# NF4 quantizer of a fused two-layer transformer: two bounds per accumulation, scaled to 8-bit whole numbers on GpSimd

### Which function is being tuned?

```python
def nf4_quant_dequant(w):
    flat = w.reshape(-1, 64)
    absmax = jnp.max(jnp.abs(flat), axis=1, keepdims=True)
    normalized = flat / jnp.where(absmax == 0, 1.0, absmax)
    bounds = (NF4_CODE[:-1] + NF4_CODE[1:]) * 0.5          # 16 codes, 15 bounds
    idx = jnp.searchsorted(bounds, normalized)
    return (NF4_CODE[idx] * absmax).reshape(w.shape)

x = layernorm(x + attn0(x));  x = layernorm(x + ternary_ffn(x))
x = layernorm(x + attn1(x))
gate = x @ nf4(w1).T;  up = x @ nf4(w2).T
x = layernorm(x + (silu(gate) * up) @ nf4(w3).T)
```

### What does the change do?

The accumulator starts from the bound nearest to zero (one saturating Relu, one min-and-add on VectorE), and the other fourteen bounds are taken in seven pairs. For a pair, GpSimd maps the normalized stripe with a tensor_scalar to an 8-bit unsigned whole number (0 on one side of both bounds, 1 between them, 2 or more beyond); ScalarE turns it by a scaled, biased Relu into the height of the pair in f32; VectorE adds or subtracts that with a plain tensor_tensor. A stripe thus takes 8 steps instead of 15, of which 7 have a GpSimd scaling. The steps are spread evenly: ten stripes over tiles 2 to 63 of the first FFN, none in the second attention, two in the second FFN's tiles up to 15. GpSimd issues the scalings of a tile after the low half of the tile before it; a stripe is rescaled after the low half of the tile that follows its last step, and its transposes start in the tile after that, between gate and up instead of after up. Some buffers lie elsewhere, and the loads of maxima for w3 come earlier.

```diff
-SHARE0 = [2, 1, 2, 2, 1, 1, 2, 2, 2, 2, 3, 2, 2, 2, 2, 2]
-FIRST = 3
-SECOND = 11
-
-SHARE_A = [5, 3, 3, 3]
-SHARE1 = [3, 3, 0, 0, 0] + [3] * 15
-
-W3_AT = {5: 0, 11: 1, 16: 2, 21: 3}
...
+ONE = 8
+
+
+
+
+PAIRS = [(0, 1), (2, 3), (4, 5), (6, 7), (9, 10), (11, 12), (13, 14)]
+NQ = 1 + len(PAIRS)
+
+
+def pair(q):
+
+    i, j = PAIRS[q - 1]
+    bi, bj, hi, hj = (float(v) for v in (BOUNDS[i], BOUNDS[j], STEPS[i], STEPS[j]))
+    s = 1.0 / (bj - bi)
+    if i < ONE:
+        return s, 0.5 - s * bi, -hi, hi + hj, -1
+    return -s, 0.5 + s * bj, -hj, hi + hj, 1
...
+STRIPES0 = 10
+CUM0 = [max(0, NQ * STRIPES0 * (n - 2) // (N0 - 3)) for n in range(N0)]
+CUM1 = [NQ * STRIPES0 + min(2 * NQ, max(0, 2 * NQ * (n - 3) // 12)) for n in range(N1)]
+
+
+def steps_at(phase, n):
+
+    cum, before = ((CUM0, 0), (CUM1, NQ * STRIPES0))[phase]
+    return range(cum[n - 1] if n else before, cum[n])
+
+
+def tile_of(m):
+
+    phase = int(m >= NQ * STRIPES0)
+    return phase, next(n for n, c in enumerate((CUM0, CUM1)[phase]) if c > m)
+
+
+FIRST_AT = [tile_of(NQ * s) for s in range(12)]
+DONE_AT = [tile_of(NQ * s + NQ - 1) for s in range(12)]
...
+W3_AT = {2: 0, 3: 1, DONE_AT[10][1] + 2: 2, DONE_AT[11][1] + 2: 3}
+ROWS_AT = 10
+
+T_PLAN = sorted([(0, DONE_AT[s][1] + 2 + g, 0, "w", s, g) for s in range(NSTR) for g in range(3)]
+                + [(0, NT0 * b + 8 + kt, 1, "x", b - 1 if b else B - 1, kt) for b in range(B) for kt in range(KT)]
+                + [(1, 5 + kt, 1, "x", B - 1, kt) for kt in range(KT)] + [(1, ROWS_AT, 1, "rows", 0, 0)])
...
+        rise = [[view(big, 23072, STRIPE), reg] for reg in (view(attn, 0, STRIPE), view(w_reg, 0, STRIPE))]
+        one_rise = [[view(big, 23072, 704, BF16), reg] for reg in (view(attn, 0, 704, BF16), view(w_reg, 0, 704, BF16))]
+        t_odd = [view(attn, 1408, 352, U8), view(attn, 5632, 352, U8)]
+        t_even = [view(attn, 1760, 352, U8), view(attn, 6144, 352, U8)]
...
-            for s in range(2, 5):
-                sp.wait_ge(nf.rel, NB * (s - 1))
+            for s in range(2, NSTR + 4):
+                sp.wait_ge(nf.rel, NQ * (s - 1))
                 load_stripe(s)
-            sp.wait_ge(a_wq, 1)
-            sp.wait_ge(v_wq, 1)
-            load_am3(0)
-            for s in range(5, NSTR):
-                sp.wait_ge(nf.rel, NB * (s - 1))
-                load_stripe(s)
-                sp.wait_ge(v_am3, s - 4)
-                load_am3(s - 4)
-            for s in range(NSTR, NSTR + 4):
-                sp.wait_ge(nf.rel, NB * (s - 1))
-                load_stripe(s)
+                if 3 <= s <= 6:
+                    load_am3(s - 3)
...
+            def whole(m):
+
+                s, q = divmod(m, NQ)
+                scale, offset, _, _, _ = pair(q)
+                pool.wait_ge(nf.xn, s + 1)
+                wait(pool, nf.rel, m - 3 if q == 2 else m - 1)
+                t, done = ((t_even, nf.tp), (t_odd, nf.ta))[q % 2]
+                pool.tensor_scalar(t[tile_of(m)[0]], nraw[s % 2], scale, offset, ALU.mult, ALU.add).then_inc(done, 1)
+
+            def quantizer(phase, n):
+
+                for s in range(NSTR + 4):
+                    if FIRST_AT[s] == (phase, n + 2):
+                        norm(s)
+                last = len((CUM0, CUM1)[phase]) - 1
+                for m in steps_at(phase, min(n + 1, last)) if n < last else ():
+                    if m % NQ:
+                        whole(m)
+                for s in range(NSTR + 4):
+                    if DONE_AT[s] == (phase, n - 1):
+                        dequant(s)
...
                 lo0(n)
-                if n == 2:
-                    norm(0)
-                if n == 4:
-                    norm(1)
+                if n:
+                    quantizer(0, n)
                 if b >= 1 and j == 2:
-                    dequant(2 * b - 1)
                     add_x(b - 1, (0, 1))
                 if b >= 1 and j == 3:
                     add_x(b - 1, (2, 3))
-                if b >= 1 and j == 5:
-                    norm(2 * b + 1)
-                if j == 10:
-                    dequant(2 * b)
-                if b < B - 1 and j == 13:
-                    norm(2 * b + 2)
 
             add_x(B - 1, range(TT))
             pool.wait_ge(s_bo1, 16)
             for b in range(B - 1):
-                pool.wait_ge(t_lo, t_x(b + 1) + 4)
+                pool.wait_ge(t_lo, T_OF_X[0, b, KT - 1] + 1)
                 add_bo(1, b)
-            dequant(NSTR - 1)
-            norm(NSTR)
-            norm(NSTR + 1)
+            dequant(STRIPES0 - 1)
...
                 lo1(n)
-                if n == 1:
-                    dequant(NSTR)
-                if n == 4:
-                    norm(NSTR + 2)
-                if n == 9:
-                    dequant(NSTR + 1)
-                if n == 12:
-                    norm(NSTR + 3)
-                if n == 14:
-                    dequant(NSTR + 2)
-                if n == 19:
-                    dequant(NSTR + 3)
+                quantizer(1, n)
...
-            def relus(m0, n):
-                for m in range(m0, m0 + n):
-                    s, k = divmod(m, NB)
-                    if k == 0:
-                        act.wait_ge(nf.xn, s + 1)
-                    wait(act, nf.stt, m - 1)
-                    act.activation(nrel[m % 2], nraw[s % 2], ACT.Relu, scale=BIG,
-                                   bias=-BIG * float(BOUNDS[k])).then_inc(nf.rel, 1)
+            def height(m):
+                s, q = divmod(m, NQ)
+                phase = tile_of(m)[0]
+                wait(act, nf.stt, m - 1)
+                if q == 0:
+                    act.wait_ge(nf.xn, s + 1)
+                    act.activation(one_rise[phase][m % 2], nraw[s % 2], ACT.Relu, scale=BIG,
+                                   bias=-BIG * float(BOUNDS[ONE])).then_inc(nf.rel, 1)
+                    return
+                _, _, factor, both, _ = pair(q)
+                if q % 2:
+                    act.wait_ge(nf.ta, 4 * s + q // 2 + 1)
+                else:
+                    act.wait_ge(nf.tp, 3 * s + q // 2)
+                t = (t_even, t_odd)[q % 2][phase]
+                act.activation(rise[phase][m % 2], t, ACT.Relu, scale=factor, bias=both).then_inc(nf.rel, 1)
+
+            def heights(steps):
+                for m in steps:
+                    height(m)
...
+            def t_hi_groups(phase, n, place):
+                for i, (_, _, _, kind, of, k) in groups_at(phase, n, place):
+                    if kind == "w":
+                        t_hi_w(i, of, k)
+                    elif kind == "x":
+                        t_hi_x(i, of, k)
+
             for n in range(2, N0):
                 b, j = divmod(n, NT0)
+                steps = steps_at(0, n)
                 silu(0, n)
-                steps = SHARE0[j] if b or j >= FIRST else 0
-                m0 = steps_before(0, b, j)
-                early = min(steps, 1)
-                relus(m0, early)
-                if b >= 1 and j in (4, 5, 6):
-                    t_hi_w(t_stripe(2 * b - 1) + j - 4, 2 * b - 1, j - 4)
-                if j in (8, 9, 10, 11):
-                    t_hi_x(t_x(b) + j - 8, B - 1 if b == 0 else b - 1, j - 8)
-                if j in (12, 13, 14):
-                    t_hi_w(t_stripe(2 * b) + j - 12, 2 * b, j - 12)
+                t_hi_groups(0, n, 0)
+                heights(steps[:1])
+                t_hi_groups(0, n, 1)
                 hi0(n)
...
+                heights(steps[1:])
...
-            m0 = steps_before(1, 0, 0)
-            relus(m0, 4)
...
-                relus(steps_before(1, b, 0), SHARE_A[b])
                 o_evac(1, b)
             silu(1, 1)
-            relus(steps_before(2, 0, 0), SHARE1[0] + SHARE1[1])
...
-                    w3_groups(between)
+                    between()
...
+            def t_groups(phase, n, place):
+                for i, (_, _, _, kind, of, k) in groups_at(phase, n, place):
+                    if kind == "w":
+                        t_weights(i, of, k)
+                    elif kind == "x":
+                        t_x_group(i, 11 if phase else 3 + n // NT0, of, k)
+                    else:
+                        t_free(i)
+                        pe.wait_ge(v_diag, 1)
+                        for t in range(2):
+                            m = pe.matmul(t_ps[:, t * P:(t + 1) * P], ones[:, :], diag3[:, t * P:(t + 1) * P],
+                                          start=True, stop=True)
+                        m.then_inc(t_mm, 1)
+
             def ffn0():
                 for n in range(2, N0):
-                    b, j = divmod(n, NT0)
-                    gate_up(0, n)
-                    if b >= 1 and j in (4, 5, 6):
-                        t_weights(t_stripe(2 * b - 1) + j - 4, 2 * b - 1, j - 4)
-                    if j in (8, 9, 10, 11):
-                        t_x_group(t_x(b) + j - 8, 3 + b, B - 1 if b == 0 else b - 1, j - 8)
-                    if j in (12, 13, 14):
```

(191 more changed lines are left out.)

1 line of the change is left out of this document (added).

### Where does the old version spend its time?

The page is one execution under the profiler, slowest core; times in us unless marked ns, Lnnn a source line. Parts: engine busy times, 40 slices in busy tenths (PEclk is TensorE's granted clock), DMA queues, the critical chain, the costliest instruction groups (busy, mean ns, idle before and its releaser), DMA issues.

```text
span 1022.8 us, 11457 instructions
## 1 busy us (share of the span) xinstructions
PE 923.6 (90%) x4260; PEld 453.3 (44%) x4260; DVE 696.6 (68%) x943; ACT 536.0 (52%) x669; POOL 331.1 (32%) x199
## 2 busy tenths in 40 slices
PE   7989788998999899989987898796797999999996
PEld 4555433443454344444453554343343444444442
DVE  1576579999999889999958887598994231131145
ACT  4546736676686578658734567386673022112210
POOL 0652322246444736363365200332332022012100
PEclk9998998999999999999997999897988999999998
DMA  9920430000010000100000000000000000100101
GB/s 355 416 118 1 198 136 1 29 1 28 1 57 1 29 29 29 58 29 28 2 1 29 1 1 1 29 1 29 1 1 1 1 0 1 42 1 1 42 11 72
DMA packets 9991, 46.23 MB, mean 45 GB/s; under 512 B 1488, under 2 KB 2256, under 8 KB 7120
## 3 DMA queue, kind: packets, MB, share of 16 engines
q1 hardware_dynamic: 9360, 44.46, 11.5%
q10 hardware_dynamic: 576, 1.05, 0.3%
HBM read 41.31 MB, written 4.19 MB: 44 GB/s over the span
## 4 chain that ended last, share of the span: by engine, by line
PE 40%; DVE 26%; DVEq 13%; ACT 7%; issue 5%; POOL 4%; DMA 2%; SPq 2%; POOLq 0%; ACTq 0%
PE bank L1067 11%; DVE big L1277 10%; DVEq L1278 10%; PE bank L932 9%; PE bank L943 9%; DVE sring L1262 3%; ACT big L604 3%; PE bank L1022 3%; POOL x_nat L483 2%; DVE stats L1177 2%; PE bank L804 2%; DMA sc_bc<-dsc_in 2%; ACT x_nat L585 2%; PE bank L856 1%; PE bank L886 1%
## 5 line engine op out<-in xcount | busy, mean ns | idle before, releaser
L1277 DVE SCALAR_TENSOR_TENSOR big<-big 128x1408 f32<-128x1408 bf16 x168 | 307.6, 1831 | 17.1 <-ACT big L604 13.8
L604 ACT ACTIVATE big<-big 128x1408 bf16<-128x1408 f32 x180 | 243.7, 1367 | 27.1 <-DVE big L1277 16.8
L943 PE MATMUL bank<-x_reg,big 128*128 128x512 f16 x1040 | 246.4, 384 | 5.3 <-ACT sring L612 5.3
L932 PE MATMUL bank<-x_reg,big 128*128 128x512 f16 x1040 | 247.4, 385 | 4.0 <-issue 2.0
L459 POOL TENSOR_TENSOR attn<-sring,attn 128x512 f16<-128x512 f32 x64 | 108.7, 1698 | 200.2 <-ACT attn L620 200.2
L932 PEld LDWEIGHTS bank<-x_reg,big 128*128 128x128 fp8e4 (+1 forms) x1040 | 103.1, 99 | 132.8 <-issue 14.0
L943 PEld LDWEIGHTS bank<-x_reg,big 128*128 128x128 fp8e4 (+1 forms) x1040 | 102.6, 99 | 131.0 <-ACT sring L612 7.2
L1262 DVE SCALAR_TENSOR_TENSOR sring<-bank,u_sc,sring 128x512 f32<-128x512 f32 x108 | 80.5, 745 | 112.2 <-PE bank L943 101.8
L1022 PE MATMUL bank<-big,attn 128*128 128x512 fp8e4 x512 | 128.7, 397 | 0.7 <-DVE attn L1352 0.7
L612 ACT ACTIVATE sring<-bank,g_sc 128x512 f32<-128x512 f32 x108 | 73.1, 677 | 102.3 <-PE bank L932 99.9
L518 POOL TENSOR_TENSOR attn<-sring,attn 128x512 f16<-128x512 f32 x24 | 31.7, 1323 | 192.0 <-ACT attn L634 192.0
(11 more groups left out here) (135 smaller groups left out, 963.5 us busy)
## 6 DMA issues: line engine op xcount, KB each, us to landing
big<-w_in SPq DMA_DIRECT2D x20, 704.0 KB, 4.2
big<-gate_T_in SPq DMA_DIRECT2D x4, 1024.0 KB, 11.8
big<-up_T_in SPq DMA_DIRECT2D x4, 1024.0 KB, 21.9
x_nat<-x_nat_in SPq DMA_DIRECT2D x4, 1024.0 KB, 22.2
big<-down_T_in SPq DMA_DIRECT2D x4, 1024.0 KB, 19.9
x_reg<-x_T_in SPq DMA_DIRECT2D x3, 1024.0 KB, 19.7
out<-x_nat SPq DMA_DIRECT2D x3, 1024.0 KB, 3.9
attn<-w_in SPq DMA_DIRECT2D x4, 704.0 KB, 4.8
```

Of the source, the lines that this page charges most:

```text
L604: act.activation(nrel[m % 2], nraw[s % 2], ACT.Relu, scale=BIG, bias=-BIG * float(BOUNDS[k])).then_inc(nf.rel, 1)
L932: m = pe.matmul(gate_ps(n)[:, :], w, x, start=(i == 0), stop=(i == len(ops[0]) - 1))
L943: m = pe.matmul(up_ps(n)[:, :], w, x, start=(i == 0), stop=(i == len(ops[1]) - 1))
L1277: STT(out=acc, in0=r, scalar=float(STEPS[k]), in1=acc, op0=ALU.min, op1=ALU.add).then_inc(nf.stt, 1)
```

### How fast was the old version?

| what | before |
|---|---|
| time, median of 3 (lowest to highest) | 1029.48 us (1027.56 to 1029.69) |
| profiled execution: its time, its span | 1024.6 us, 1022.8 us |
| TensorE busy | 923.6 us (90%) |
| VectorE busy | 696.6 us (68%) |
| ScalarE busy | 536.0 us (52%) |
| GpSimd busy | 331.1 us (32%) |
| accumulations on VectorE (L1277), 168 | 307.6 us, mean 1831 ns |
| Relus on ScalarE (L604), 180 | 243.7 us, mean 1367 ns |
| silu times up on VectorE (L1262), mean | 745 ns |
| high half of the first FFN on ScalarE (L620), mean | 629 ns |

### Did it help?

Slower: a run takes 3.4% more time than it did.

The changed kernel takes 1060.94 us (median of four runs, 1060.32 to 1062.37) against 1028.52 us before (again a median of four, with one run more than the three above): a ratio of 1.034, 95% interval 1.030 to 1.037. It is slower by about 32 us; 1001 us had been forecast.

What follows compares the result with a forecast made beforehand. TensorE was taken to be near the bound in the first FFN, VectorE to bind the early second FFN. 1029 - 36 (second attention and second FFN) + 8 (first FFN) = 1001 us, between 976 and 1030.

Steps and rivals of the forecast that it cites:

- the first FFN: First FFN: 24 us of waits for the rescaling against 15 us of present TensorE idle, net 8 us lost.
- Second attention and second FFN: Stages after the first FFN: fewer VectorE accumulations there save 36 us together, 14 us and 22 us.
- the accumulations that leave the second attention and the way into the FFN: Second attention and way into FFN: twenty accumulations, 41 us of VectorE, leave; a third, 14 us, put on the path.
- the second FFN's tiles that fall to TensorE's pace: Early second FFN: fifteen tiles with three accumulations each fall from 6.67 to 5.18 us, saving 22 us.
- The price of a scaling: GpSimd, first FFN: a 1408-column scaling costs about 1.4 us, more beside VectorE; seventy add 100 us or more.
- The wait for the rescaling: First FFN, transposes between gate and up: about 7 us of chain against 3.5 us of TensorE work; 24 us over eight stripes.
- The loop low half, scaling, height, high half, low half: First FFN, strongest way to slower: scalings past 2 us, loop above 6.5 us a tile, 45 us lost, ending near 1038 us.
- 15 us of TensorE's idling to be won in the first FFN: First FFN: TensorE's present idle, about 4% of 365 us, stands against the 24 us of waits.

### Why was the prediction wrong?

The change was forecast to save 28 us (1029 to 1001) and cost 32 us (1028.5 to 1060.9). The step that failed is the first FFN: it was to lose 8 us net, 24 us of waits for the rescaling less 15 us of TensorE's idling won back, and it lost 71.8 us. The main cause is the order in which the changed kernel issues its work there, at two places. With the weight transposes issued two tiles later, 35.7 us of the 71.8 went (the kernel then took 1028.0 us), and with each 8-bit scaling of tiles 13 to 52 also issued one tile earlier, into four buffers instead of two, 27.4 us more (997.9 us). Of the 8.7 us that remain the cause stays open; TensorE still idles some 10 us more in that stage than in the kernel before.

- **Second attention and second FFN: right in sum.** The forecast put 14 us on the accumulations that leave the second attention and the way into the FFN, and 22 us on the second FFN's tiles that fall to TensorE's pace, 36 us in all. The traces show 17.6 us and 18.3 us, 35.9 us in all. The two misses of about 4 us cancel, which is luck. The second FFN's tiles fell to TensorE's pace as forecast (silu-ups 5.6 us apart, with transposes of x between them, instead of 6.7 without); why the attention gave 17.6 us was not looked into. (Its 14 us were a third of twenty accumulations at 2.07 us; their mean was 1.83 us.)
- **The price of a scaling: right.** 1.4 us was estimated from a tensor_scalar of 2048 columns; it took 1.58 us on average, and 1.37 us at its fastest.
- **The wait for the rescaling: seen, but sized at 3 us for each of eight stripes, 24 us in all.** It was 58.1 us in the trace, 7.3 us each. The forecast set silu-up, high half, low half, scaling and rescaling, about 7 us, against 3.5 us of TensorE's own work; by its own figures that is 3.5 us a stripe, 28 us in all, and 13 us net, far from 71.8 either way. The sum left out that ScalarE makes a height, and waits for that height's scaling, ahead of the high half: in the first of the eight waits the high half starts 1.8 us after silu-up was done. It also counted GpSimd as free whenever it was needed; the longest wait, 11.3 us, comes where the additions to x stand ahead of the low half. In the old kernel the same place of the transposes, without any scaling, made waits of 4.6 us at seven stripes and cost 20 us (1048.9 us). So the place makes such waits by itself, and the scalings lengthen them: halved in length, they left 42.4 us of the 58.1.
- **The slow clock behind each wait: missed.** After 5.2 us of idling the granted clock stood at 0.55 for the next 4.1 us, near the 1.2 GHz level, and eight matmuls took 3.29 instead of 1.89 us. Over the eight waits the slow matmuls and transposes made 14.4 us.
- **The loop low half, scaling, height, high half, low half: named as the way to slower, on the condition that scalings stretch past 2 us, and put at nothing in the sum.** On average they did not stretch, and the loop was costly all the same. Each scaling stood behind the low half of one tile and ahead of the high half of the next, so whatever GpSimd had to do in between (a normalization, a rescaling, additions to x) went straight into ScalarE's and VectorE's order. Issuing it a tile earlier gave 27.4 us back with the same GpSimd work.
- **15 us of TensorE's idling to be won in the first FFN: it did not come.** TensorE idled 85.4 us in that stage instead of 24.9, now behind GpSimd instead of VectorE, and even with both places mended it idled 35.4 us.

Two readings fell on the way. The 58.1 us of waits and the 14.4 us of slow matmuls add up to the loss of the first FFN, but with the transposes moved only 35.7 us came back: other waits, behind late scalings, took the place of the rest (ScalarE's waits for scalings rose from 123 to 164 us). And with the high half put ahead of the heights on ScalarE the kernel got slower by 26 us (1054.3 against 1028.0 us); a likely reason, read from the program order alone, is that a later height makes a later accumulation, which VectorE does ahead of the next silu-up.

### What carries over to other kernels?

When work moves to an engine with room, follow the program order of every engine that it now passes through, once round, and look for room to place each producer a tile ahead of its consumer, with the buffers that this takes (four for two here). The busy share says nothing about that: with GpSimd busy 66 us of 100 in the middle of the first FFN the kernel lost 32 us, and with 83 it won 30. The total in a row of waits is not what its removal brings: here 72.5 us of waits and slow matmuls gave 35.7 us back, and other waits grew. An idle stretch of several us on TensorE is to be priced with the slow matmuls behind it, here 1.8 us for each of eight stretches of 4.2 to 11.3 us.

### What did the runs show of the hardware?

A scaling on GpSimd takes 1.37 us in most cases, and up to 2.75 us (least, median and most in ns):

```profile
L500 POOL TENSOR_SCALAR attn<-big x84: 1367/1367/2752, 151.5 to 784.6; 128x1408 uint8<-128x1408 f32 x84
```

Twelve of the 84 take 2.62 us, each beside an accumulation of VectorE. One of them in the changed kernel, with the low half ahead of it:

```profile
329.85 1.67 POOL L472 TENSOR_TENSOR attn<-sring,attn 128x512 f16<-128x512 f32 x1
...
331.27 1.73 DVE L1294 TENSOR_TENSOR big<-big,attn 128x1408 f32<-128x1408 f32 x1 [0.76 <-ACT attn L626]
331.60 2.62 POOL L500 TENSOR_SCALAR attn<-big 128x1408 uint8<-128x1408 f32 x1
```

VectorE's accumulation ends at 333.00, and the scaling ends at 334.22, 1.22 us later: most of its undisturbed time is still to come when VectorE is done, as if it had not run beside it. The Trainium skill, on the page "SBUF — State Buffer", section "Who interferes with whom", says that GpSimd's ports are VectorE's second pair, shared under an exclusive lock, and that a VectorE instruction with two SBUF inputs contends with a GpSimd instruction that reads SBUF; the trace agrees for this pair: a scaling that began only when the accumulation ended would end at 333.00 + 1.37 = 334.37, within 0.15 us of 334.22. The other direction shows as well. The accumulation begins before the low half ends (331.52) and ends 1.48 us behind that end. In all twelve cases it does so within 0.01 us, whether it began 0.25 or 0.86 us before the low half's end, and it then takes 1.73 to 2.34 us instead of the usual 1.63; the scaling ends 1.23 us behind it each time. So these instructions take turns, one whole instruction after the other. The plain accumulation itself was no cheaper than the one it replaced: 1.76 to 1.91 us on average against 1.83 us, with a median of 1.63 us in both kernels.
